# Layer 0: the placing of a batch in fewer steps of the next attention, its scatters spaced by steps

**Profiler page.** The page is one execution under the profiler, slowest core; times in us unless marked ns, Lnnn a source line. Parts: engine busy times, 40 slices in busy tenths (PEclk is TensorE's granted clock), DMA queues, the critical chain, the costliest instruction groups (busy, mean ns, idle before and its releaser), DMA issues. The chain is left out here.

```text
span 2952.2 us, 35372 instructions
## 1 busy us (share of the span) xinstructions
PE 2482.6 (84%) x12480; PEld 1332.1 (45%) x12480; DVE 1813.2 (61%) x4051; ACT 1170.6 (40%) x2095; POOL 787.5 (27%) x494
## 2 busy tenths in 40 slices
PE   6898971956888699889899979989988989997996
PEld 2333331323545344545554635554454545453554
DVE  5666762236867474477767357748447775835774
ACT  1433430312333153256535146635325653514662
POOL 1004335710000042034323023414203432402441
PEclk8999985975878799999999989999999999999998
DMA  7411026883300200244420124430024442012442
GB/s 227 134 37 17 16 84 174 260 263 134 100 12 1 108 1 1 87 107 108 108 79 8 72 58 117 118 110 14 8 88 101 114 108 79 8 43 73 112 124 73
DMA packets 113984, 257.07 MB, mean 87 GB/s; under 512 B 37223, under 2 KB 57319, under 8 KB 107787
## 3 DMA queue, kind: packets, MB, share of 16 engines
q1 hardware_dynamic: 93978, 220.26, 25.0%
q10 hardware_dynamic: 12656, 25.97, 3.6%
q0 software_dynamic: 7168, 8.50, 1.1%
HBM read 119.81 MB, written 29.74 MB: 51 GB/s over the span
## 5 line engine op out<-in xcount | busy, mean ns | idle before, releaser
L857 POOL TENSOR_SCALAR pbuf<-pbuf,recip 128x1024 f32<-128x1024 f32 x128 | 364.4, 2847 | 950.0 <-DVE recip L761 950.0
L806 ACT ACTIVATE pbuf<-ps,least 128x1024 f32<-128x1024 f32 x256 | 284.1, 1112 | 298.0 <-DVE least L754 219.8
L754 DVE CUSTOM_DVE_ANT_0 ps<-ps,mask 128x1024 f32<-128x1024 f32 x256 | 308.0, 1244 | 140.7 <-PE ps L686 139.7
L583 POOL TENSOR_SCALAR pbuf<-pbuf,recip 128x512 f32<-128x512 f32 x128 | 200.0, 1574 | 460.3 <-DVE recip L504 460.3
L686 PE MATMUL ps<-kH,qT 64*128 64x512 f32 x1024 | 271.2, 650 | 49.2 <-ACT pbuf L806 46.5
L711 PE MATMUL ps<-work,vh 128*64 128x256 f32 x2048 | 250.4, 388 | 0.0
L554 ACT ACTIVATE pbuf<-ps,least 128x512 f32<-128x512 f32 x256 | 172.5, 685 | 157.3 <-DVE least L494 157.3
L768 DVE STREAM_TRANSPOSE pbuf<-pbuf 128x2048 f32<-128x2048 f32 (+1 forms) x128 | 226.3, 1768 | 0.8 <-issue 0.8
L1505 ACT ACTIVATE early<-ps 128x1536 f32<-128x1536 f32 x86 | 123.9, 1440 | 201.1 <-PE ps L1338 200.0
L1578 DVE TENSOR_REDUCE mh<-ps 128x3 f32<-128x1536 f32 x86 | 150.0, 1745 | 65.7 <-PE ps L1327 63.8
L711 PEld LDWEIGHTS ps<-work,vh 128*64 128x64 f32 x2048 | 137.8, 138 | 94.5 <-issue 35.7
(11 more groups left out here) (343 smaller groups left out, 4066.8 us busy)
## 6 DMA issues: line engine op xcount, KB each, us to landing
work<-pbuf SPq DMA_DIRECT2D x784, 96.0 KB, 2.5
work<-pbuf ACTq DMA_DIRECT2D x240, 96.0 KB, 2.9
early<-in_L_wgu SPq DMA_DIRECT2D x22, 768.0 KB, 12.1
expert_rows<-zero_rows SPq DMA_DIRECT2D x16, 1024.0 KB, 11.6
yg<-expert_rows SPq DMA_DIRECT2D x16, 1024.0 KB, 6.1
early<-in_L_wd SPq DMA_DIRECT2D x22, 384.0 KB, 13.5
arena<-in_L_wo SPq DMA_DIRECT2D x8, 1024.0 KB, 9.0
arena<-in_L_wff SPq DMA_DIRECT2D x4, 2048.0 KB, 9.5
```

The lines of the kernel that those rows point to most:

```text
L583: nc.gpsimd.tensor_scalar(x, x, recip[:, n % 8:n % 8 + 1], None, mult).then_inc(probs_ready[1], 1)
L754: nc.vector.tensor_tensor_reduce(out=x, in0=x, in1=mask, scale=1.0, scalar=FMAX, op0=add, op1=ALU.min, accum_out=least[:, n % 8:n % 8 + 1])\
L806: nc.scalar.activation(to, x, ACT.Exp, bias=least[:, n % 8:n % 8 + 1], scale=-1.0, accum_out=sums[:, n % 8:n % 8 + 1]).then_inc(taken, 1)
L857: nc.gpsimd.tensor_scalar(unit(n), unit(n), recip[:, n % 8:n % 8 + 1], None, mult).then_inc(pool_divided, 1)
```

**Timings so far.**

- measured, median of 3 runs: 2947.93 us (2946.91 to 2952.27)
- the profiled execution's own time: 2953.97 us
- its span in the profile: 2952.2 us
- TensorE busy: 2482.6 us (84%)
- VectorE busy: 1813.2 us (61%)
- ScalarE busy: 1170.6 us (40%)
- GpSimd busy: 787.5 us (27%)
- last search of maxima in layer 0 starts at: 396.17 us
- mean granted TensorE clock: 0.917 of full speed

**Computes.**

```python
# layer 0, cross attention: H = 16, DK = 16
scores = jnp.einsum('bhqd,bhkd->bhqk', Q, K) / math.sqrt(DK)
scores = jnp.where(m == 0, jnp.float32(-1000000000.0), scores)
attn = jax.nn.softmax(scores, axis=-1)
out = jnp.einsum('bhqk,bhkd->bhqd', attn, V)
...
# layer 0, experts: 64 experts, TOP_K = 8, CAPACITY = 64, over all 2048 tokens in order
probs = jax.nn.softmax((x @ gate_w.T).astype(jnp.float32), axis=-1)
topk_p, topk_i = jax.lax.top_k(probs, TOP_K)
topk_p = topk_p / jnp.sum(topk_p, axis=-1, keepdims=True)
onehot = jax.nn.one_hot(topk_i.reshape(-1), NUM_EXPERTS, dtype=jnp.int32)
pos_all = jnp.cumsum(onehot, axis=0) - 1
pos = jnp.take_along_axis(pos_all, flat_e[:, None], axis=1)[:, 0]
dispatch = dispatch.at[flat_e, pos].set(x_rep, mode='drop')
...
y_tok = y[flat_e, jnp.minimum(pos, CAPACITY - 1)]
out = (y_tok * w[:, None]).reshape(T, TOP_K, H).sum(axis=1)
```

**Modification.** It renumbers the parts of a batch's result, routing and placing, which brings them closer together and ahead in each engine's order. GpSimd's scatters get a place ten steps earlier, and before each of them a wait on the stream's step: scatter j of batch b waits for step `base[b] + 43 + 2j // 3`, at the latest for the last one. A wait of the division is added too.

```diff
-        def scatter(b, tiles):
+        def scatter(b, tiles, hold=None):
             for t in tiles:
                 for k in range(TOPK):
+                    if hold:
+                        hold(t * TOPK + k)
...
-                at["back", b, i] = t + 31.6 + i
-                at["project", b, i] = t + 33.6 + i
-                at["rows", b, i] = t + 38.6 + i
-            at["logits", b, 0] = t + 40.6
-            at["place", b, 0] = t + 43.6
+                at["back", b, i] = t + 31.6 + 0.7 * i
+                at["project", b, i] = t + 33.1 + 0.7 * i
+                at["rows", b, i] = t + 37.4 + 0.6 * i
+            at["logits", b, 0] = t + 38.7
+            at["place", b, 0] = t + 40.7
...
                 def hand_out(b):
-                    yield base[b] + 53
+                    first = base[b] + 43
+
+                    def hold(j):
+                        step = min(first + 2 * j // 3, NSTEP + LAG - 1)
+                        pool.wait_ge(keys_ready, step - LAG + 1)
+
+                    yield first
                     pool.wait_ge(placed, 2 * b + 1)
                     pool.wait_ge(fill_out, 32)
                     for t in range(NT if b < B - 1 else NT // 2):
                         if t == NT // 2:
                             pool.wait_ge(placed, 2 * b + 2)
-                        scatter(b, [t])
+                        scatter(b, [t], hold)
...
                 def routed(b):
-                    yield base[b] + 41.6
+                    yield base[b] + 39.4
...
                         v.wait_ge(job_ready, nth[k] + 1)
                         o = job(k).rearrange("p (t s r) -> p t s r", t=NT, s=4)
+                        if b or g:
+                            v.wait_ge(normed, b * QUADS + g)
...
                     for n, last in enumerate(layernorm_steps(nc, link, x1, x1n, stats)):
-                        yield t0 + 35.45 + n * 0.5
+                        yield t0 + 34.3 + n * 0.2
...
-                    yield t0 + 41.3
+                    yield t0 + 39.3
...
-                    yield t0 + 41.9
+                    yield t0 + 39.6
...
-                    yield t0 + 42.5
+                    yield t0 + 39.9
...
-                    yield t0 + 44.3
+                    yield t0 + 41.2
...
-                    yield t0 + 44.9
+                    yield t0 + 41.5
...
-                    yield t0 + 45.5
+                    yield t0 + 41.8
...
                     for half in range(2):
-                        yield t0 + 46.3 + 1.5 * half
+                        yield t0 + 42.1 + 1.05 * half
...
-                        yield t0 + 46.8 + 1.5 * half
+                        yield t0 + 42.45 + 1.05 * half
...
-                        yield t0 + 47.3 + 1.5 * half
+                        yield t0 + 42.8 + 1.05 * half
                         nc.vector.tensor_reduce(w8[:, some, :], junk[:, some], AX.X, add).then_inc(placed, 1)
```

**Forecast.** The prediction took the serial order of TensorE and VectorE in layer 0's attention to set the pace. Its terms, -5 - 3 + 6 = -2 us, gave 2946 us, range 2938 to 2955 us.

**After the run.** The kernel now needs 0.96% more time.

The changed kernel takes 2976.68 us (median of 9 runs) against 2948.54 us (median of 10), a ratio of 1.0096 with a 95% interval of 1.0081 to 1.0111: 28 us slower. The profiled execution has a span of 2976.3 us.

The account below looks back on a forecast made before the run.

Parts of the forecast that it names:

- a denser placing: Placing drawn from some 8.7 steps into 6, its six large VectorE operations of 1.22 us each 0.35 step apart; no work removed.
- Dense placing, 2 us lost for each of three batches: Placing in three batches: VectorE asked 5.4 us a step against 3.5, partly covered by TensorE's other products; +6 us in all.
- The pace of a plain step, taken as 3.5 us: Layer 0 attention: a plain step takes 3.5 us, from six searches in 21 us.
- Five us given back in the first batch: First batch's routing mostly leaves the way of the fourth's layernorm and keys; 11 slow steps get some 5 us back.
- Three us from the third batch's placing: Third batch: the placing's product leaves the tail after the last search, where the clock is low; 3 us gained.
- The scatters at no gain and no cost: GpSimd's scatters carry nothing to the end, and spacing them buys nothing; 0 us.
- The rival for a slower kernel: Dense placing holds searches the full 4 us in each of three batches, clock stays low, nothing given back; 2958 us, slower 0.17.

**Why the prediction was wrong.**

Forecast were 2946 us (2938 to 2955) and no change; measured were 2976.68 us against 2948.54, a ratio of 1.0096 (1.0081 to 1.0111).

**The main cause is the second layernorm (of attention plus residual), whose 5 us of small VectorE operations the new numbers put ahead of the search of step 35 of each batch.** (A search is VectorE's one operation per step that takes the row maxima of the step's scores.) With that move alone in the old kernel, every other engine's order untouched, the kernel took 2970.9 us, ratio 1.0069 (1.0041 to 1.0098): 21 us more by the medians, 12 to 29 by the interval, where the whole change cost 28. The same layernorm just as dense, but behind that search, took 2955.81 us, ratio 1.0023 (1.0005 to 1.0041). The mechanism has two parts. TensorE may not write new scores before the search has read the last, so it idles: 3.56, 4.56 and 3.51 us in the three batches of the changed kernel, where the longest wait for a search in these stretches was 0.89 us. Then, at once or a few us later, it runs at a lower clock: behind the 4.56 us a group of transposed scores took 2.74 us and, some 8 us later, 1.43 us again, and the step's matmuls behind that wait took 8.1 us instead of 4.8; with the layernorm moved alone the granted clock of such a piece of 6.8 us was 0.55 of full, near the lower of the two levels of 1.2 and 2.4 GHz. Each of three batches lost 6 to 8 us so, 21.2 us of the 39 us by which the last search came late; 8.7 of the 39 us came back behind it. The Trainium skill, TensorE: Matmul & The Clock Gate, section "HAM oscillation — how this bites in real kernels", describes TensorE falling back to half clock over a wait for its operand; the traces agree, with a wait for VectorE in the place of one for a DMA. The Trainium skill, Perfetto Trace Analysis, section "Matmul Optimizations", says that it's "important that matmuls execute back-to-back in batches"; the trace agrees, with the group that took 2.74 us behind the wait instead of 1.43.

Point by point:

- **The change was read as a denser placing.** This is the step that failed: the prediction counted the placing, which it took to shrink from 8.7 steps to 6 (from the rows to the last reduction the diff's numbers give 10.2 and 6.45), as the only dense block, and gave the earlier projections and the layernorm at 0.2 step apart no term at all. All the renumbering of projections and layernorm, put alone into the old kernel, took 2973.94 us, ratio 1.0077 (1.0054 to 1.0101).
- **Dense placing, 2 us lost for each of three batches, was near in its sum and not in its parts.** Put alone into the old kernel, 1.9 steps later than in the changed one since the logits kept their place, it took 2954.68 us, ratio 1.0021 (0.9995 to 1.0046), and by its trace 6.1 of 8.1 us fell into the second batch: that the sum fits is luck. At its early place it seems to cost more: with the projections put back and the layernorm behind the search, its parts 0.25 step apart (0.5 in the old kernel), the changed kernel took 2963.92 us, ratio 1.0056 (1.0032 to 1.0079), 18 us above the old one. Some 6 us of that can be the layernorm's spacing: parts 0.2 step apart behind the search cost as much in the old kernel. In the changed kernel the second batch's placing makes TensorE wait 4.27 us for a search, and the clock is 0.50 for the 7 us behind it. Early routing and placing alone, with the layernorm at its old spacing, stay untested.
- **The pace of a plain step, taken as 3.5 us, was read too high.** It is a mean over a mixed stretch: its six searches start at 334.76, 340.11, 343.12, 346.12, 349.12 and 352.62 us, so the first step, still in the second batch's placing, took 5.4 us and the others 3.0 or 3.5.
- **Five us given back in the first batch, where routing gets out of the way of the fourth batch's layernorm, did not come on balance.** The slow stretch moved instead of going: against the old kernel the changed one fell from 8.5 us behind at step 38 to 16.0 at step 44, and was 9.5 behind at step 54, so 7.5 us were lost first and 6.5 given back. The early placing met the same layernorm and the keys: TensorE waited 6.9 us there (1.8 before) for VectorE to take the keys out of the one PSUM bank that all small products share.
- **Three us from the third batch's placing, moved out of the end, had the right sign.** The stretch from the last search to the experts' first gather shrank from 121.3 to 112.6 us; but the 7.6 us lost in the steps just before it, where the placing now stood among the last searches, paid for that.
- **The scatters at no gain and no cost were right.** With their old place and no waits on steps the changed kernel took 2975.91 us against 2976.68. The third batch's last scatter starts 11 us before the fourth's first was released by its own placing (484.30 and 495.51 us).
- **The rival for a slower kernel, 2958 us with the searches held by the placing,** had the effect, a held search and a low clock behind it, and the placing does that in the second batch. But it left out the layernorm, the block that does it in all three, and so had a third of the size (10 of 28 us).

How the 28 us divide between the layernorm and the rest stays open. Put into the old kernel, the layernorm's place cost 21 us. Taken out of the changed kernel, with the layernorm moved back behind the search, it gave 16 us back in its steps and only 8 us of the time (2968.42 us, ratio 1.0073, 1.0041 to 1.0105, which overlaps the changed kernel's interval): 4 us went into the placing stretches, and 7 us into the end, of which 4 us in one piece that ran at a clock of 0.61 instead of 1.00 (3 us less lag ahead of step 33 make up the sum). Put into the old kernel one at a time, the renumbering of projections and layernorm cost 27 us and that of routing and placing 7 us by the medians, where all together cost 28; with intervals of some 7 us to either side that is no proof that they do not add. How far such a split repeats from execution to execution was not measured; single executions of the old kernel on one chip went from 2934 to 2969 us. So the layernorm's place is shown to be enough for most of the loss, and not to be all of it; how much of the remainder is the early placing and how much the clock at the end stays open.

**What to carry to other kernels.**

When programs are merged by position numbers, ask of each renumbered block which gate instruction it now stands ahead of. The cost of a block is not its share of a step's average load but the wait of the bound engine at that gate, less the other work that engine has between two gates (here one or two us against a block of 5, an estimate from TensorE's 1.4 us between the scores' end and its last product before the wait). After a wait of some us the slower clock can nearly double the bill: in the second batch 3.7 us of longer wait and 3.3 us of slower matmuls. Price every block that a diff moves, the small operations too: some twenty operations of 0.1 to 0.4 us in a row were 4.7 us ahead of the search (292.66 to 297.34 us), as much as four of the large ones of 1.22 us.

**What was not expected of the hardware.**

- A wait of 2.74 us was already followed by the low clock: line 1335 at 1.23 us instead of 0.70, and line 1346 at 2.75 us instead of 1.43. Waits of 0.9 us in the old kernel's same place were not (clock 1.00 throughout 279 to 297 us). The fall need not stand right behind the wait: in the third batch of the changed kernel, after a wait of 3.51 us, line 1335 still took 0.70 us, and 1.23 us from 403.40 us on, 5.8 us later.
- The same ending chain, from the last exponential to the fourth batch's layernorm, took 10.6 us in the old and the changed kernel, at a clock of 1.00, and 14.1 to 15.7 us in six of the eight experiments, at clocks of 0.55 to 0.62. Profiled executions of kernels that differ only far ahead of it thus differ by 4 to 5 us at the end.
- GpSimd's add of the fourth batch's residual stands behind the scatters, which now wait on steps. It ran beside VectorE's placing, and both were slower: 4.77 us, where it took 3.23 us in the old kernel and 2.78 us with the scatters put back; VectorE's operation took 1.81 us instead of 1.22. Timelines of GpSimd and of VectorE in the changed kernel:

```profile
334.22 4.77 POOL L1295 TENSOR_TENSOR x<-x,gbo 128x256 f32<-128x256 f32 x4
```

```profile
334.94 1.81 DVE L1748 TENSOR_TENSOR raw<-key,k 128x1024 f32<-128x1024 f32 x1
...
341.85 1.22 DVE L1748 TENSOR_TENSOR raw<-key,k 128x1024 f32<-128x1024 f32 x1
```
